# Another order of the work of all five engines, small loads issued first, and sixteen more matmuls on the identity

## The chip, the cores and the metric

One Trainium2 chip, all 8 of its cores. Each core takes 4 of the 32 images and texts and runs the same program on its own data; the cores exchange nothing. The metric is the device time in microseconds (us) of the slowest core.

## What is computed

An image branch, a text branch, and three further stages on the two joined (cut to what matters here):

```python
# image: 16x16 patches, projected to 128, a class token and positions added: 197 rows
h = concat([cls, patches(x) @ conv_w + conv_b]) + pos_embed
for i in range(4):                                   # DEPTH
    y = layernorm(h) * ln1_w[i] + ln1_b[i]
    q, k, v = heads(y @ qkv_w[i] + qkv_b[i])         # 8 heads of 16
    h = h + softmax(q @ k.T / 4) @ v @ proj_w[i] + proj_b[i]
    y = layernorm(h) * ln2_w[i] + ln2_b[i]
    h = h + gelu(y @ fc1_w[i] + fc1_b[i]) @ fc2_w[i] + fc2_b[i]
# text: a tree position for each of the 77 tokens, from a queue walk over the tokens, times powers of p
X[t] = concat(onehot(side), X[parent][:-2]);  text = X * p ** arange(128)
# joined: 274 rows; layernorm, attention with normalised q and k, an MLP of 512,
# then layernorm and a mixture of 8 experts of which each row takes the best 2
```

The inputs `x` (32, 3, 224, 224) and all weights are float32.

## The kernel before

Each core's four images run through four layers, so there are 16 **items** (`i = 4 * layer + image`), pipelined by hand: while item `i` has its scores taken for the softmax, item `i + 1` has its row maxima taken, and item `i - 1` goes through its MLP. The work is cut into small functions, called units here (`scores(i, u)`, `scores_for_max(i, u)`, `maximum(i, u)`, and so on), each of which belongs to one engine, waits on semaphores, and raises one. `build_program` then lists, for SP, POOL, DVE, ACT and PE, every unit in the order in which that engine runs it. These five lists are what sets the order of the work: an engine that waits in one unit holds back all that stand behind it.

The opening is what the prediction speaks of most. PE first runs 26 matmuls on the identity (`wake_up`, L342). Then come the patch projections: `embed(n, c)` is half of image `n`, 8 matmuls at L355, in records of two passes each. ACT copies the right halves of the patches beforehand (`right_halves`, L191). DVE adds the position (`add_position`, L324), and takes statistics (L611, L615); POOL takes the reciprocal root (`first_rstd`, L558 to L561); DVE normalises (`first_norm`, L623); PE turns (`turn_first`, L819); ACT scales (`first_scaled`, L725); PE projects to queries and keys (`project_in`, L832). ACT and DVE split the result into a high and a low part (L734, L630), and SP's DMAs stack these into `qst` and `kst` (`stack_high`, `stack_low`, L527 and L534). The first matmul that reads the stacks is `scores_for_max(0, 0)` (L792).

Beside it runs the text branch. ACT issues the load of the tokens (`load_tokens`, L164), as it does those of the positions (`load_positions`) and of the small per-layer vectors (`load_small`, L169 to L171). `query_key_biases_by_side` (L176) is ACT's first use of the latter, and stands in ACT's list before the tokens' load. `walk_tokens` on DVE (L258 to L274, 16 small steps) does the queue walk, and PE's `spread_tokens` (L373, L377) waits for its end. `tree_matrices` on DVE (L288 to L298) and six `tree_round`s on PE (L389, L396) do the rest. `powers_of_p` is 15 tiny DVE steps, `zero_keys` two DVE copies into `kst`, `first_turned_weights` four DVE copies (L310) of the first layer's weights, for which SP loads 192 KB (`load_first_qkv`, L452).

`stay_active(count)` issues `count` matmuls of the identity on itself into a bank that nobody reads; each shows as two records of L342. Before the change there are 3, ahead of `project_in(0)`.

In the layers, `values(i, c, what)` (L809) sums the softmax's numerators and denominators, and `project_out(i)` (L851) needs them divided: Ln and Exp on ACT (L712, L716), then a product on DVE (L655).

```python
    def stay_active(count):
        for k in range(count):
            pe.matmul(C.bank[2][:, 0:D], C.ident[:, :], C.ident[:, :], start=True, stop=True)
```

## Time and profile before

| what | us |
|---|---|
| median of 3 runs | 357.78 (357.17 to 358.11) |
| the profiled execution, its own time | 358.9 |
| its span on the slowest core (core 2) | 357.1 |
| spans of the other seven cores | 349.1 to 353.2 |
| PE busy on the slowest core | 325.1 (91%) |
| DVE, ACT, POOL busy | 264.5, 211.9, 111.3 |

A span runs from a core's first instruction to its last; the profiled execution's own time is 1.8 us more than the longest of them. PE in the profile is TensorE, DVE VectorE, ACT ScalarE, POOL GpSimd, SP the queue that issues most DMAs. The "clock" is the granted clock of TensorE as a share of 2.4 GHz; it has two levels, 0.5 (1.2 GHz) and 1.0. In a row of the timeline the first number is the start, the second the duration, both in us, and in brackets stands how long the engine had been idle before, and what ended that.

### The profile page before, as it was taken

What the parts mean: (1) busy time and instruction counts of PE and PEld (TensorE: products, weight loads), DVE (VectorE), ACT (ScalarE), POOL (GpSimd) and SP (SyncE); (2) the same over time, 40 slices, a digit from 0 to 9 for tenths busy, and PEclk for the clock granted to TensorE, in tenths of its full rate; (3) what the DMA queues carried; (4) which work ended last, traced back from release to release, by engine and by line L of the source; (5) the groups of instructions that cost most, each with busy time, mean ns of one, the idle gap of its engine ahead of it and who ended that gap; (6) DMA issues with size and microseconds to landing.
All of it is one profiled execution on the core that took longest, in us unless ns stands there. A gap on an engine that the chain in (4) does not pass through costs nothing.

```text
span 357.1 us, 8187 instructions; the slowest of 8 cores (349.1 to 357.1 us)
## 1 busy us (share of the span) xinstructions
PE 325.1 (91%) x2937; PEld 267.6 (75%) x2937; DVE 264.5 (74%) x936; ACT 211.9 (59%) x432; POOL 111.3 (31%) x199
## 2 busy tenths in 40 slices
PE   7959999898998999999889988989889899999994
PEld 7849896766776676767767766866677799998994
DVE  6064657776786788768777886887875799999993
ACT  1314424777976997988678866755725345434341
POOL 8110211222251315452452141665472605010000
PEclk9977999999999999999999999999999999999999
DMA  7991552344515311121112111000000303041400
GB/s 119 138 140 30 160 164 88 137 125 95 176 35 141 92 60 41 42 71 46 38 59 69 48 49 46 3 4 3 0 0 17 113 3 126 14 132 18 127 18 16
DMA packets 31404, 24.98 MB, mean 70 GB/s; under 512 B 6135, under 2 KB 30045, under 8 KB 30851
## 3 DMA queue, kind: packets, MB, share of 16 engines
q1 hardware_dynamic: 30891, 24.28, 26.6%
q8 instruction: 23, 0.38, 0.5%
q10 hardware_dynamic: 472, 0.17, 0.3%
q14 instruction: 18, 0.15, 0.2%
HBM read 14.01 MB, written 0.60 MB: 41 GB/s over the span
## 4 chain that ended last, share of the span: by engine, by line
PE 40%; issue 24%; POOL 13%; DVE 10%; DMA 6%; ACT 3%; SPq 3%; ACTq 0%; POOLq 0%; DVEq 0%
PE bank L1467 7%; PE bank L1476 7%; PE bank L355 5%; DVE att_xm L677 3%; PE bank L1227 3%; DMA emb_tok<-in_x_txt_dram 3%; POOL att_rm L569 3%; POOL h L584 2%; POOL att_rs L561 2%; PE bank L809 2%; SPq L534 2%; DMA emb_small<-in_L_tok_qkv_b_dram 2%; POOL prep_ew_lo L592 2%; PE bank L1220 1%; PE bank L792 1%
## 5 line engine op out<-in xcount | busy, mean ns | idle before, releaser
L601 DVE TENSOR_REDUCE att_negm<-bank 99x2 f32<-99x394 f32 x128 | 68.3, 559 | 11.0 <-PE bank L792 10.5
L707 ACT ACTIVATE att_E<-bank 99x396 f32<-99x396 f32 (+1 forms) x128 | 58.8, 499 | 12.8 <-PE bank L780 10.2
L792 PE MATMUL bank<-kst,qst 112*99 112x396 f32 x128 | 48.0, 397 | 6.3 <-DMA kst<-att_parts 3.6
L780 PE MATMUL bank<-qst,kst 114*99 114x198 f32 (+1 forms) x256 | 47.2, 278 | 0.5 <-ACT att_E L707 0.2
L780 PEld LDWEIGHTS bank<-qst,kst 114*99 114x99 f32 (+1 forms) x256 | 35.6, 165 | 5.3 <-ACT att_E L707 1.9
L792 PEld LDWEIGHTS bank<-kst,qst 112*99 112x99 f32 x128 | 20.2, 164 | 17.7 <-DVE att_negm L601 7.6
L558 POOL TENSOR_TENSOR att_ve<-att_mv,eps 99x2 f32<-99x2 f32 x16 | 3.4, 212 | 91.0 <-DVE att_mv L615 91.0
L809 PE MATMUL bank<-att_E,vblk 98*32 98x198 f32 (+1 forms) x512 | 27.9, 335 | 0.2
L809 PE MATMUL bank<-att_E,oblk 98*32 98x198 f32 (+1 forms) x512 | 27.8, 334 | 0.0
L355 PE MATMUL bank<-emb_w,emb_img 112*98 112x128 f32 x128 | 24.1, 346 | 0.9 <-DMA emb_w<-in_L_tok_conv_w_dram 0.9
L1428 ACT ACTIVATE tail_mid_hi<-layers_fc 128x548 fp32r<-128x548 f32 x21 | 13.8, 659 | 16.9 <-DVE layers_fc L1380 14.9
L355 PEld LDWEIGHTS bank<-emb_w,emb_img 112*98 112x98 f32 x128 | 22.8, 264 | 1.2 <-DMA emb_w<-in_L_tok_conv_w_dram 1.1
L623 DVE TENSOR_SCALAR att_xn<-h,att_mv,att_rs 99x128 f32<-99x128 f32 x32 | 12.5, 431 | 14.3 <-POOL att_rs L561 14.3
L1467 PE MATMUL bank<-tail_u_hi,prep_ew_hi 128*128 128x274 f32 x64 | 20.9, 326 | 0.0
L754 ACT ACT_TABLE_LOAD x16 | 20.5, 1283 | 0.3
L747 ACT ACT_TABLE_LOAD x16 | 20.5, 1283 | 0.3
L1380 DVE SCALAR_TENSOR_TENSOR layers_fc<-bank,tail_eb,tail_spread 128x274 f32<-128x274 f32 x42 | 19.7, 496 | 0.6 <-PE bank L1467 0.3
L809 PEld LDWEIGHTS bank<-att_E,vblk 98*32 98x32 f32 (+1 forms) x512 | 14.2, 109 | 7.6 <-issue 1.8
L809 PEld LDWEIGHTS bank<-att_E,oblk 98*32 98x32 f32 (+1 forms) x512 | 14.9, 109 | 6.5 <-issue 2.5
L566 POOL TENSOR_TENSOR att_vm<-att_mm,eps 99x2 f32<-99x2 f32 x16 | 3.3, 208 | 52.4 <-DVE att_mm L669 52.0
L1476 PE MATMUL bank<-tail_mid_hi,prep_ew_hi 128*128 128x274 f32 x64 | 19.2, 300 | 0.0
L876 PE MATMUL bank<-layers_fc,att_mid 128*99 128x128 f32 x128 | 17.4, 279 | 1.6 <-ACT att_mid L752 1.4
(220 smaller groups left out, 826.3 us busy)
## 6 DMA issues: line engine op xcount, KB each, us to landing
qst<-att_parts SPq DMA_DIRECT2D x48, 99.0 KB, 2.6
kst<-att_parts SPq DMA_DIRECT2D x96, 49.5 KB, 2.3
tail_spread<-weights_dram SPq DMA_DIRECT2D x4, 1096.0 KB, 5.8
emb_img<-in_x_dram SPq DMA_DIRECT2D x9, 196.0 KB, 8.6
tail_ew<-in_L_ffn_w_dram SPq DMA_DIRECT2D x1, 1024.0 KB
tail_ew<-in_L_ffn_w_dram SPq DMA_DIRECT2D x2, 512.0 KB
emb_img<-in_x_dram SPq DMA_DIRECT2D x6, 98.0 KB, 6.2
layers_w_qkv<-in_L_tok_qkv_w_dram SPq DMA_DIRECT2D x1, 576.0 KB
```

The costliest lines, as they stand in the source:

```text
L355: mm = pe.matmul(patch_bank[0:TP, c * D:(c + 1) * D], img[n % BUFS][:, 7 * c:7 * c + 7, x:x + PT * (GRID - 1) + 1:PT], w[:, x, :], start=( ...
L601: dve.tensor_reduce(negm[p][:, c_, g::PAIRS], src, AX.X, ALU.max, negate=True).then_inc(maxed, 1)
L707: act.activation(E[c_][0:nk, g, :, :], score_bank[u % 2][0:nk, 0:2 * NTP].rearrange("p (j t) -> p j t", j=2), ACT.Exp, scale=HD ** -0.5).t ...
L747: act.preload_act_table_set("gelu_and_others")
L754: act.preload_act_table_set("natural_log_exp_and_others")
L780: mm = pe.matmul(score_bank[u % 2][0:nk, j * NTP:(j + 1) * NTP], kst[q4][0:GUARD + 2, j, g, c_ * CP:c_ * CP + nk], qst[q4][0:GUARD + 2, g, :],
L792: pe.matmul(max_bank[u % 2][0:CP, 0:2 * NTP], qst[q4][0:GUARD, g, c_ * CP:(c_ + 1) * CP], kst[q4][0:GUARD, :, g, :], start=True, stop=True ...
L809: mm = pe.matmul(pv_bank[32 * g:32 * g + 32, what * NTP:(what + 1) * NTP], lhs, E[c_][0:nk, g, j, :], start=(c_ == 0 and what == 0 and j = ...
L876: mm = pe.matmul(out_bank[0:CP, c_ * D:(c_ + 1) * D], mid[p][:, f, c_ * CP:(c_ + 1) * CP], C.fc2[:, l, f, :], start=(f == 0), stop=(f == 1))
L1380: dve.scalar_tensor_tensor(out=scaled[x % 3][:, f, :], in0=hidden_bank[f][:, 0:S], scalar=C.eb1[:, e, f:f + 1], in1=spread[n % 2][:, e, :] ...
L1467: mm = pe.matmul(hidden_bank[f][:, 0:S], C.ew1s[wp][:, e, f * 128:(f + 1) * 128], us[n % 2][xp][:, :], start=(m == 0), stop=(m == 2))
L1476: mm = pe.matmul(sum_bank[:, 0:S], C.ew2s[wp][:, e, f, :], mid[x % 3][xp][:, f, :], start=False, stop=(e == NE - 1 and f == 1 and m == 2))
```

## The change

Four things, in one edit:

- **Identity matmuls.** `stay_active` runs 5 ahead of `turn_first(0)`, 6 (it was 3) ahead of `project_in(0)`, and 8 ahead of `scores_for_max(0, 0)`: 19 in place of 3.
- **Loads.** ACT issues the tokens first, then the positions, then the small vectors, and does its first copies of the image before it uses the small vectors. SP issues the 192 KB of the first layer's weights behind image 1 and no longer ahead of everything. In SP's list the second item's high parts also pass the first item's guard row (`store_guard(0)`).
- **Two waits on POOL.** `first_rstd(i)` and `second_rstd(i)` wait for POOL's own previous result before they overwrite its input.
- **All five lists** are the same units in another order, from the first unit to nearly the last. No unit is added or dropped.

```diff
@@ first_rstd, second_rstd @@
         pool.wait_ge(var, 2 * i + 2)
+        if i >= 1:
+            pool.wait_ge(rstd, i)
...
         pool.wait_ge(var2, 2 * i + 2)
+        if i >= 1:
+            pool.wait_ge(rstd2, i)
@@ scores_for_max @@
+        if i == 0 and u == 0:
+            M.stay_active(8)
@@ turn_first @@
+        if i == 0:
+            M.stay_active(5)
@@ project_in @@
         if i == 0:
-            M.stay_active(3)
+            M.stay_active(6)
@@ the lists of SP and PE, two places of many @@
-                load_first_qkv(sp, C, A)
                 M.load_convolution(1)
...
                 L.values(9, 1, 1)
+                L.project_out(9)
...
```

Three places of the lists. First, ACT at its start, before (`emb_tok` holds the tokens, `emb_small` the small vectors, `emb_img_49` is the buffer of image 0):

```order
L171 DMA emb_small<-in_L_tok_qkv_b_dram 4x384
L181 DMA emb_pos<-in_L_tok_pos_embed_dram 98x2x128
L182 DMA emb_conv_bias<-in_L_tok_conv_b_dram 98x128
L183 DMA emb_conv_bias<-in_L_tok_cls_token_dram 1x128
L185 DMA emb_pos<-in_L_tok_pos_embed_dram 1x128 x2
L176 ACTIVATE emb_by_side<-emb_small 4x128 x2
L164 DMA emb_tok<-in_x_txt_dram 4x77
L165 DMA emb_pw<-in_L_txt_p_dram 77x1
L191 ACTIVATE emb_img_49<-emb_img_49 48x98x8 x2
```

and the same place now:

```order
L164 DMA emb_tok<-in_x_txt_dram 4x77
L165 DMA emb_pw<-in_L_txt_p_dram 77x1
L181 DMA emb_pos<-in_L_tok_pos_embed_dram 98x2x128
L182 DMA emb_conv_bias<-in_L_tok_conv_b_dram 98x128
L183 DMA emb_conv_bias<-in_L_tok_cls_token_dram 1x128
L185 DMA emb_pos<-in_L_tok_pos_embed_dram 1x128 x2
...
L171 DMA emb_small<-in_L_tok_qkv_b_dram 4x384
L191 ACTIVATE emb_img_49<-emb_img_49 48x98x8 x2
L176 ACTIVATE emb_by_side<-emb_small 4x128 x2
```

The tokens' load no longer stands behind an instruction that waits for the small vectors, which are now the last to be issued.

Second, PE from `embed(1, 0)` to the first matmul on the stacks, before:

```order
L355 MATMUL bank<-emb_w,emb_img_50 98x128 x8
L819 MATMUL bank<-ident,att_xn 128x99 x2
L389 MATMUL bank<-emb_X,emb_Q 77x2 x4
...
L342 MATMUL bank<-ident 128x128 x3
L832 MATMUL bank<-att_yT,layers_w_turned 128x198 x2
L355 MATMUL bank<-emb_w,emb_img_50 98x128 x8
L389 MATMUL bank<-emb_X,emb_Q 77x4 x4
...
L355 MATMUL bank<-emb_w,emb_img_51 98x128 x8
L792 MATMUL bank<-kst,qst 99x396
```

and now (lines behind L560 are numbered up to 8 higher: L827 is `turn_first`, L840 `project_in`, L798 `scores_for_max`):

```order
L355 MATMUL bank<-emb_w,emb_img_50 98x128 x8
L342 MATMUL bank<-ident 128x128 x5
L827 MATMUL bank<-ident,att_xn 128x99 x2
L342 MATMUL bank<-ident 128x128 x6
L840 MATMUL bank<-att_yT,layers_w_turned 128x198 x2
L355 MATMUL bank<-emb_w,emb_img_50 98x128 x8
L389 MATMUL bank<-emb_X,emb_Q 77x2 x4
...
L355 MATMUL bank<-emb_w,emb_img_51 98x128 x16
L827 MATMUL bank<-ident,att_xn 128x99 x2
L342 MATMUL bank<-ident 128x128 x8
L798 MATMUL bank<-kst,qst 99x396
```

Three tree rounds stood ahead of the first matmul on the stacks, and now one does; the second image's turn now comes ahead of it.

Third, DVE between the statistics of image 0 and its normalisation. Before, L623 `att_xn` followed L615 at once. Now:

```order
L619 BN_AGGR att_mv<-att_st 99x2 x2
L288 COPY emb_cols<-bank 77x12
L291 TENSOR_TENSOR emb_P<-bank,emb_cols 77x308
L293 TENSOR_TENSOR emb_Q<-bank,emb_cols 77x308
L297 TENSOR_SCALAR emb_X<-emb_cols 77x4 x2
L252 CAST kst<-emb_guard 128x792 x2
L310 COPY layers_w_turned<-layers_w_qkv 128x64 x4
L627 TENSOR_SCALAR att_xn<-h,att_mv,att_rs 99x128 x2
```

The tree matrices, a zeroing of keys and the turned weights now come between them, and `walk_tokens` and `powers_of_p` come ahead of image 0's position.

## Rows read from the trace of the kernel before

**Rows 1.** Spans and granted clocks of cores 1, 2, 3 and 5.

```profile
core 1: 350.5 us, clock 0.990
core 2: 357.1 us, clock 0.984
core 3: 353.2 us, clock 0.977
...
core 5: 349.1 us, clock 0.997
```

**Rows 2.** Busy by stretch, core 2: PE, PEld, DVE, ACT, POOL; clock, DMA share, GB/s.

```profile
12.00:25.00 13.00, 8.72 (x58) 8.42 (x59) 4.49 (x27) 3.51 (x4) 0.52 (x2) 0.87 1.11 138
```

**Rows 3.** Busy by stretch, core 1.

```profile
12.00:25.00 13.00, 13.00 (x100) 12.60 (x100) 9.03 (x50) 4.16 (x6) 0.91 (x2) 0.87 1.08 141
25.00:60.00 35.00, 32.42 (x277) 27.31 (x276) 21.44 (x70) 17.31 (x41) 4.59 (x9) 1.00 0.48 141
...
100.00:300.00 200.00, 186.12 (x1784) 146.55 (x1785) 154.14 (x592) 135.39 (x283) 80.79 (x130) 0.99 0.16 47
300.00:340.00 40.00, 39.99 (x298) 37.37 (x297) 38.30 (x115) 17.58 (x33) 1.05 (x2) 1.00 0.28 69
```

**Rows 4.** Timeline of core 2, opening.

```profile
8.77 0.43 ACT L176 ACTIVATE emb_by_side<-emb_small 4x128 f32<-4x128 f32 x1 [6.75 <-DMA emb_small<-in_L_tok_qkv_b_dram]
8.78 0.26 ACTq L164 DMA_DIRECT2D emb_tok<-in_x_txt_dram  x1
...
19.11 0.19 DVE L258 CAST emb_tf<-emb_tok 4x77 f32<-4x77 int32 x1 [7.47 <-DMA emb_tok<-in_x_txt_dram]
22.60 0.58 DVE L310 COPY layers_w_turned<-layers_w_qkv 128x64 f32<-128x64 f32 x4
22.71 0.52 PE L373 MATMUL bank<-ident,emb_tf 4*77 4x4 f32 x3 [4.18 <-DVE emb_tf L274]
...
30.02 1.63 PE L342 MATMUL bank<-ident 128*128 128x128 f32 x6
31.44 1.06 PE L832 MATMUL bank<-att_yT,layers_w_turned 128*128 128x198 f32 x4
...
42.17 0.43 PE L792 MATMUL bank<-kst,qst 112*99 112x396 f32 x1
```

**Rows 5.** Timeline of core 1, PE, opening.

```profile
19.23 3.55 PE L355 MATMUL bank<-emb_w,emb_img 112*98 112x128 f32 x16
22.61 0.34 PE L819 MATMUL bank<-ident,att_xn 99*128 99x99 f32 x2
...
23.24 0.91 PE L342 MATMUL bank<-ident 128*128 128x128 f32 x6
23.98 0.84 PE L832 MATMUL bank<-att_yT,layers_w_turned 128*128 128x198 f32 x4
...
28.14 0.28 PE L389 MATMUL bank<-emb_X,emb_Q 77*77 77x4 bf16 x4 [0.68 <-DVE emb_X L330]
...
28.59 2.93 PE L355 MATMUL bank<-emb_w,emb_img 112*98 112x128 f32 x16
...
34.49 0.43 PE L792 MATMUL bank<-kst,qst 112*99 112x396 f32 x1
...
50.82 0.43 PE L792 MATMUL bank<-kst,qst 112*99 112x396 f32 x1 [0.48 <-DVE att_negm L601]
...
56.58 0.61 PE L792 MATMUL bank<-kst,qst 112*99 112x396 f32 x2 [0.80 <-DMA kst<-att_parts]
```

**Rows 6.** Timeline of core 1, DVE, opening.

```profile
20.73 0.16 DVE L288 COPY emb_cols<-bank 77x12 f32<-77x12 f32 x1
...
21.91 1.04 DVE L252 CAST kst<-emb_guard 128x792 fp32r<-128x792 f32 x2
```

**Rows 7.** Timeline of core 1 in the layers, from a last sum to its output projection.

```profile
186.60 0.85 PE L809 MATMUL bank<-att_E,oblk 98*32 98x198 f32 x16
...
188.71 0.68 PE L851 MATMUL bank<-layers_w_proj,att_oT 128*99 128x128 f32 x4
```

More of the change, by code:

```diff
@@ L1615, in _ @@
                 L.store_guard(15)
-                for u in range(0, 3):
-                    X.spread_shares(u)
+                X.spread_shares(0)
+                X.spread_shares(1)
                 X.store(0)
+                X.spread_shares(2)
                 X.spread_shares(3)
@@ L1757, in _ @@
+                L.first_norm(1)
+                M.add_position(2)
+                L.first_statistics(2)
+                M.zero_keys(2)
+                L.maximum(0, 0)
+                L.first_norm(2)
+                for u in range(1, 4):
+                    L.maximum(0, u)
+                M.copy_known(1)
+                for u in range(4, 7):
+                    L.maximum(0, u)
+                L.low_parts(1)
+                L.maximum(0, 7)
+                L.values_with_bias(0)
                 M.copy_known(2)
-                M.add_position(2)
@@ L1877, in _ @@
                 L.second_norm(6)
+                L.maximum(8, 3)
                 L.low_parts(9)
-                for u in range(3, 7):
+                for u in range(4, 7):
                     L.maximum(8, u)
@@ L2065, in _ @@
-                X.top_two(2)
-                X.scale_hidden(1, 1, 0)
+                for u in range(5, 8):
+                    X.low_hidden(0, u)
+                X.top_two(2)
+                X.scale_hidden(1, 0, 0)
+                X.shares(2)
+                X.scale_hidden(1, 0, 1)
+                X.scale_hidden(1, 1, 0)
+                X.expert_residual(0)
+                X.low_rows(2)
                 X.scale_hidden(1, 1, 1)
-                X.shares(2)
-                X.expert_residual(0)
@@ L2177, in _ @@
                 L.first_scaled(3)
-                L.exponential(1, 0)
-                L.exponential(1, 1)
+                for u in range(0, 4):
+                    L.exponential(1, u)
                 L.high_parts(3)
-                for u in range(2, 6):
+                for u in range(4, 7):
                     L.exponential(1, u)
@@ L2189, in _ @@
                 L.exponential(2, 0)
+                L.exponential(2, 1)
                 L.first_scaled(4)
-                L.exponential(2, 1)
                 L.exponential(2, 2)
+                L.exponential(2, 3)
                 L.high_parts(4)
-                for u in range(3, 7):
+                for u in range(4, 7):
                     L.exponential(2, u)
@@ L2227, in _ @@
                 L.exponential(5, 0)
+                L.exponential(5, 1)
                 L.first_scaled(7)
-                L.exponential(5, 1)
                 L.exponential(5, 2)
+                L.exponential(5, 3)
                 L.high_parts(7)
-                for u in range(3, 7):
+                for u in range(4, 7):
                     L.exponential(5, u)
@@ L2363, in _ @@
                 J.copy_m(1)
-                for u in range(0, 3):
+                for u in range(0, 4):
                     J.hidden(0, u)
@@ L2467, in _ @@
-                L.project_in(2)
+                L.scores_for_max(1, 2)
+                L.scores_for_max(1, 3)
                 L.scores(0, 4)
+                L.scores_for_max(1, 4)
+                L.scores(0, 5)
+                L.scores_for_max(1, 5)
+                L.scores(0, 6)
+                L.scores_for_max(1, 6)
+                L.scores(0, 7)
+                L.scores_for_max(1, 7)
                 L.values(0, 0, 0)
+                L.turn_maxima(1)
                 L.values(0, 0, 1)
-                for u in range(0, 3):
-                    L.scores_for_max(1, u)
@@ L2499, in _ @@
-                L.turn_second(0)
-                L.values(1, 0, 0)
-                L.scores_for_max(2, 5)
+                L.project_in(3)
+                L.scores_for_max(2, 3)
+                L.scores(1, 4)
+                L.values(1, 0, 0)
+                L.scores(1, 5)
+                L.scores(1, 6)
+                L.scores_for_max(2, 4)
+                L.turn_second(0)
+                L.scores_for_max(2, 5)
+                L.project_values(2)
+                pe.wait_ge(L.lo, 8)
@@ L3033, in _ @@
                 X.first_layer(2, 0, 1)
+                X.second_layer(1, 5)
                 X.first_layer(2, 1, 0)
-                for u in range(5, 8):
-                    X.second_layer(1, u)
+                X.second_layer(1, 6)
+                X.second_layer(1, 7)
                 X.first_layer(2, 1, 1)
```

853 lines of the change are left out of this document (409 added, 444 removed).

## The prediction

> **What bounds the kernel now.** I read the spans by core first, because the metric is the slowest core's. Core 2 takes 357.1 us, core 3, the next, 353.2, and core 5 349.1 [rows 1]: 3.9 us hang on one core, so the first question is what core 2 does that the others don't. The busy time by stretch answers where. Between 12 and 25 us PE is busy for 8.72 of 13 us on core 2 and for all 13.00 on core 1 [rows 2, 3]. The timeline of core 2 says why [rows 4]. ACT waited for the small vectors until 8.77 us, and only then, at 8.78, issued the load of the tokens. They were in use at 19.11, 10.3 us later; DVE had stood idle for them for 7.47 us with image 0's position queued behind, and PE idle for 4.18 us until 22.71, behind the walk over the tokens. The first matmul on the stacks starts at 42.17 us on core 2 and at 34.49 on core 1 [rows 4, 5]. That is a lag of 7.7 us, of which 6.6 are left in the spans.
>
> Elsewhere PE is the bound. On core 1 it is busy for 13.00 of 13, then 32.42 of 35, 186.12 of 200, and 39.99 of 40 us [rows 3]. So an added matmul on PE costs its own time, except where it fills a wait, and in the last stretch an order has nothing to win. The 14 us of idle between 100 and 300 us are spread over the items.
>
> The clock of TensorE is at half for part of the opening: the mean over 12 to 25 us is 0.87 on core 1 and on core 2 [rows 2, 3], while core 5 has 0.997 over its whole span, and the shortest span [rows 1].
>
> **The change part by part.**
>
> *Tokens first.* The load is issued at about 0.8 us in place of 8.78, ahead of the other small ones. Even at the 10.3 us of core 2 it lands at 11.1; the walk takes 3.5 (19.11 to 22.60 [rows 4]) and ends at 14.6. PE came to its end at 18.5 on core 2 (22.71 - 4.18 [rows 4]), and nothing moves that to before 17. So the 4.18 us are gone, and core 2 falls in with the others. What is late next is not one core but PE's own work. The slowest core then is one like core 3: 357.1 - 3.9 = 353.2 us of span. I take all 3.9 and not 6.6, because others stay where they are.
>
> *Small vectors last.* Thirteen loads are now issued in a row on ACT's queue, at 0.26 us for the one shown [rows 4] and somewhat more for larger ones: the last at an estimated 5.8 us. ACT's copies of image 0 now stand ahead of their first use, and on PE the whole of `embed(0, 1)`. Cost nothing, covered by the image; without that cover see the rivals.
>
> *First weights behind image 1.* The bytes ahead of their end are those that are ahead of image 1's end now, and image 1 is in and copied by 19.23, when its first half starts on PE [rows 5]; DVE turns them at about 21.5. Cost nothing. Image 1 lands a little earlier, but PE comes to it no sooner, being busy without a gap from 12 us [rows 3].
>
> *Waits on POOL.* Each waits for the instruction that POOL itself finished an item before: nothing. SP's one exchange of guard and high parts: the guard's first reader now stands behind image 3, nothing.
>
> *The opening on core 1, with the new lists.* Up to the start of `embed(1, 0)` PE has the same units ahead, so that stays at 19.23, and its end at 22.61 [rows 5]. DVE meanwhile does the tree matrices (20.73 to 21.91, so 1.2 us [rows 6]) from 19.3, keys for 1.04 [rows 6], the turned weights for 0.58 [rows 4] and the normalisation for another 0.6 (an estimate by those): ready at 22.7. The price of an identity matmul is (23.98 - 23.24) / 3 = 0.247 us at full clock [rows 5], and (31.44 - 30.02) / 3 = 0.473 at half clock on core 2 [rows 4]. I take the first, because on core 1 the clock has just risen there. Five of them reach 23.85, so the turn comes 1.1 us after its input and 1.2 later than now: a tenth is cover. The turn takes 0.3, six more reach 25.6, and `project_in(0)` starts there and not at 23.98: 1.6 late. With `embed(1, 1)` it takes 3.5 (23.98 to 28.14 less the wait of 0.68 [rows 5]), to 29.1. One tree round is 28.59 - 28.14 = 0.45 [rows 5]; the 0.68 us that PE waits ahead of it goes, because its input is long there. Two halves of image 2 take 5.45 (34.49 - 28.59, less one round [rows 5]), the second image's turn 0.3, the eight identity matmuls 1.98: the first matmul on the stacks starts at 37.3, 2.8 us later than now. By then two tree rounds more are still to be done than before (0.9) and one turn less (0.3). Together 3.4 us late.
>
> *What comes back.* `project_in(1)` and `project_in(2)` now stand earlier among the maxima, so the stacks of the next items are loaded sooner. On core 1 the waits of 0.80 and 0.48 us at the matmuls on the stacks [rows 5] are what that can take away: 1.3. I take both. The bounds of the whole opening: 0 if all sixteen hide in waits; at half clock up to 19 x 0.473 - 3 x 0.247 = 8.3 for the identities, with the 0.9 and the 0.3 as above, less 0.7 and 1.3 of waits: 6.9. I take 3.4 - 1.3 = 2.1, by the rows of core 1, which are those of an undisturbed core.
>
> *Layers and tail.* The other lists differ by one to three places per item. I found no place with a long wait, and two that pull in opposite directions: `project_out(9)` and `project_out(11)` now follow their last sums at once or after one unit, `project_out(10)` does no longer. A projection that follows at once waits for Ln, Exp and a product: 188.71 - 186.60 less the 0.85 of the sum, 1.3 us [rows 7]. I cost this stage at 0, between -3 (a fifth of the 14 idle us) and +3 (two such waits more, and some).
>
> *Sum.* 353.2 + 2.1 = 355.3 us of span. The profiled execution is 1.8 us above its longest span, and the median of the runs shown 1.1 below the profiled one: 355.3 + 1.8 - 1.1 = **356.0 us**, 1.8 below 357.78.
>
> *A rule weighed against this.* Core 1 has `embed(1, 0)` at 3.55 us and a later half image at 2.93 [rows 5], with the clock partly at half until 25 us [rows 3]. The Trainium skill (TensorE: Matmul & The Clock Gate, Part 1: The HAM clock gate) says that the clock is gated to half when the array has lately been little used and returned when it is busy. By that rule identity matmuls in place of waits would keep the clock at 2.4 GHz, and the sum would be that of the first rival, not the one above. On core 1 the trace only half agrees: its clock fell while PE was busy for 13.00 of 13 us, in the small matmuls of the text, and those stay where they are.
>
> **The rivals.**
>
> *The identities hold the clock, and nobody is slow: 351.9 us.* Core 5 is the case with full clock throughout, 349.1. With the same 2.1 for the opening and 0.7 for the run: 351.9. For: core 5's 4 us below core 3, whose clock is the lowest, 0.977. Against: what PE did before the clock fell on core 1, the text's small matmuls just ahead of `embed(1, 0)`, is untouched, and half clock later on (0.99 between 100 and 300 us on core 1 [rows 3]) is out of their reach. 18%.
>
> *Slower: the identities are run at half clock.* The first eleven stand right behind the text's small matmuls, where cores 1 and 2 have half clock. If it returns only after `scores_for_max(0, 0)`, nineteen cost 0.473 - 0.247 = 0.226 more each, 4.3 us together: 360.3 us. With eight of them at half clock the time passes 357.8. For: on core 2 the three were run at 0.473. Against: the density is higher than before. 17%.
>
> *The new order waits in the layers.* Two output projections that come at once, at 1.3 us each: 358.6; one: 357.3. 13%.
>
> *The tokens come in time, but the small vectors are now the late ones.* ACT stood idle for them for 6.75 us on core 2 [rows 4]; with the tokens' 10.3 under way from 5.8 they land at 16.1. ACT's two steps of 0.43 [rows 4] and the class token's take an estimated 1.9, to 18.0, and image 0's position, wanted from about 17.1 on a core like core 1, is 0.9 late: 356.9. 8%. That the change doesn't do what it says is this one: the late load only changes its name.
>
> *My forecast* has the remaining 44%, with a range of its own from 354.3 to 357.7.
>
> **How the numbers follow.** A measurement can tell about 0.3% here, 1.07 us: faster is below 356.7, slower above 358.9. Faster: four fifths of my case (0.35) and the first rival (0.18) = 0.53. Same: the rest of mine (0.09), most of the layers' case (0.10), the small vectors' (0.06) = 0.25. Slower: 0.22. The range from 351.5 to 360.4 takes in the first rival and the half-clock one, with 2 in 10 left out for an order of the layers that is better or worse than its 3 us.
>
> **What would show it.** Right: no core more than 2.5 us above the median of the cores; DVE's first step of the walk before 9 us on every core; PE without a wait of over 1 us at L373; the first matmul on the stacks at 36.5 to 38 us on all cores. Its sixteen additional identities show in L342 as 90 records in place of 58. Wrong: a core that still stands out; the first matmul on the stacks before 35 us (the identities hid in waits) or after 39 (half clock); PE idle between 100 and 300 us off 14 by more than 3 us, which would make the layers' order, and not the opening, the cause.

## The result: 8 us slower, on every core

| | before | changed |
|---|---|---|
| median of 4 runs each, us | 357.48 (356.99 to 358.11) | 365.60 (363.56 to 367.72) |
| ratio, 95% interval | | 1.0236 (1.0193 to 1.0279) |
| slowest core of the profiled execution | 357.1 (core 2) | 365.9 (core 2) |
| its other seven cores | 349.1 to 353.2 | 358.7 to 361.3 |

The forecast was 356.0 with a range to 360.4; the time lies outside it. Spans and clocks of the changed kernel, for [rows 1]:

```profile
core 0: 360.8 us, clock 0.980
core 1: 359.0 us, clock 0.983
core 2: 365.9 us, clock 0.972
core 3: 358.8 us, clock 0.984
core 4: 361.3 us, clock 0.979
core 5: 360.3 us, clock 0.970
```

Not one core is slow here, but all of them. To see where, I cut each core's span at two marks that both kernels have, the table load that ACT does ahead of `hidden(0)` and ahead of `hidden(15)`. They are these rows of ACT, here the changed kernel's core 1 (start, duration):

```profile
65.43 1.28 ACT L751 ACT_TABLE_LOAD   x1
...
249.12 1.28 ACT L751 ACT_TABLE_LOAD   x1
```

The same for all kernels of this study, as means over the eight cores of the profiled execution. "Mean span" is the mean over the cores and the runs, with that of the kernel before in the same comparison in brackets (its own level moved between comparisons by up to 2 us). In some executions the cores of one die show a lower granted clock and take some per cent longer; these are left out of the ratios and mean spans. "Long issues" counts, for each core, those of the 144 stacking DMAs that SP took over 0.75 us to issue, where the median is 0.59.

| kernel | ratio (95% interval) | mean span | opening | layers | last stretch | long issues |
|---|---|---|---|---|---|---|
| before | | | 64.6 | 181.7 | 106.0 | 3.6 |
| **changed** | 1.0236 (1.0193 to 1.0279) | 360.6 | 65.0 | 184.6 | 111.0 | 11.6 |
| opening_new | 1.0051 (1.0021 to 1.0080) | 355.7 (352.1) | 65.2 | 185.3 | 106.0 | 9.4 |
| layers_new | 1.0109 (1.0046 to 1.0172) | 356.1 (352.1) | 65.7 | 185.6 | 105.9 | 6.6 |
| tail_new | 1.0170 (1.0113 to 1.0227) | 358.2 (352.1) | 64.8 | 181.5 | 111.3 | 3.4 |
| tokens_first | 1.0071 (1.0022 to 1.0119) | 354.4 (352.1) | 66.8 | 181.5 | 106.0 | 3.5 |
| tokens_ahead | 0.9987 (0.9949 to 1.0025) | 352.1 (352.5) | 62.6 | 182.4 | 105.9 | 3.8 |
| ids_only | 1.0159 (1.0044 to 1.0273) | 356.5 (351.4) | 67.2 | 183.1 | 105.9 | 9.1 |
| opening_no_ids | 1.0033 (0.9992 to 1.0075) | 355.2 (352.5) | 67.4 | 181.5 | 106.0 | 4.4 |
| new_no_ids | 1.0333 (1.0239 to 1.0427) | 363.7 (352.5) | 67.4 | 184.9 | 110.7 | 6.4 |
| more_at_wake_up | 1.0243 (1.0165 to 1.0322) | 363.3 (352.5) | 73.7 | 183.1 | 106.0 | 8.3 |
| opening_sp_old | 1.0282 (1.0182 to 1.0381) | 360.9 (351.4) | 70.7 | 183.5 | 105.9 | 8.3 |
| tail_pool_old | 1.0063 (1.0017 to 1.0110) | 352.6 (351.4) | 63.5 | 181.8 | 107.2 | 3.4 |
| tail_pe_old | 1.0851 (1.0754 to 1.0948) | 381.7 (351.4) | 64.7 | 181.3 | 136.2 | 3.3 |
| layers_pool_old | none (two runs) | 351.9 (350.7) | 62.9 | 182.2 | 105.9 | 6.4 |
| layers_sp_old | 1.0123 (1.0076 to 1.0170) | 354.3 (350.7) | 63.9 | 183.9 | 105.9 | 5.9 |
| new_pool_tail_old | 1.0174 (1.0113 to 1.0234) | 356.3 (350.7) | 65.7 | 183.9 | 107.4 | 11.0 |
| new_pool_old | 1.0103 (1.0063 to 1.0142) | 355.6 (351.8) | 65.0 | 183.2 | 107.3 | 11.4 |
| pool_alone | 1.0386 (1.0302 to 1.0470) | 363.4 (351.8) | 63.7 | 184.1 | 115.0 | 3.9 |
| best_try | 1.0023 (0.9982 to 1.0064) | 350.8 (350.7) | 62.8 | 182.0 | 105.9 | 3.3 |

So the changed kernel lost 0.4 us in the opening, 3.0 in the layers and 5.0 in the last stretch. The last stretch is the cleanest column: with the lists of before it is 105.9 or 106.0 in every kernel. The layers are less sharp: kernels that have before's lists there and before's number of matmuls in the opening show 181.3 to 182.4.

### The last stretch after the change

DVE's rows of `expert_norm(0)` and `(1)` on core 1, three normalisations each (L1079 is L1071 of before):

```profile
264.64 2.35 DVE L1079 TENSOR_SCALAR layers_b_v<-h,joint_mv,joint_rs 99x128 f32<-99x128 f32 x3
266.91 0.84 DVE L1079 TENSOR_SCALAR tail_ew<-h,joint_mv,joint_rs 99x128 f32<-99x128 f32 x3
...
280.50 2.34 DVE L1079 TENSOR_SCALAR layers_b_proj<-h,joint_mv,joint_rs 99x128 f32<-99x128 f32 x3
```

POOL at the same time, `add_attention(1)`, then `(2)`:

```profile
264.75 1.09 POOL L1064 TENSOR_TENSOR h<-h,tail_ew 99x384 f32<-99x384 f32 x1
265.92 0.99 POOL L1066 TENSOR_TENSOR h<-h,tail_b 99x384 f32<-99x384 f32 x1
...
280.66 1.03 POOL L1064 TENSOR_TENSOR h<-h,tail_ew 99x384 f32<-99x384 f32 x1 [0.27 <-DVE tail_ew L1126]
281.77 0.99 POOL L1066 TENSOR_TENSOR h<-h,tail_b 99x384 f32<-99x384 f32 x1
```

PE behind it (in brackets its wait), and PE's busy time and clock in two slices:

```profile
267.04 0.46 PE L1170 MATMUL bank<-ident,layers_b_v 99*128 99x99 f32 x3 [1.86 <-DVE layers_b_v L1079]
...
282.90 0.46 PE L1170 MATMUL bank<-ident,layers_b_proj 99*128 99x99 f32 x3 [1.09 <-DVE layers_b_proj L1079]
```

```profile
265.00:270.00 5.00, 2.87 (x18) 2.20 (x17) 3.84 (x15) 1.50 (x5) 1.83 (x2) 0.85 0.00 0
270.00:275.00 5.00, 5.00 (x26) 3.83 (x25) 2.65 (x18) 2.58 (x9) 0.00 (x0) 0.80 0.01 2
```

What is to be seen: the same three DVE instructions take 0.84 us at 266.91, when POOL is done, and 2.35 at 264.64, when POOL works beside them. POOL itself is hardly slower (1.09 and 0.99). PE waits for DVE, the clock falls, and on core 1 the next matmuls run partly at 1.2 GHz (0.85 and 0.80 of full; on core 5 the clock is 0.71 and 0.61 in these slices, and before it is 1.00 on both). Over the whole last stretch TensorE is at half clock for 7.9 us, where it was for 1.4 (means over the cores). Half of the 6.5 us more is lost, so by this estimate 3.2 of the 5.0 us are the clock.

Before, the first group took 0.85 and `add_attention(1)` came 1.8 us later. The second group met `add_attention(2)` already then, but for one of POOL's two additions only (1.60 us):

```profile
259.92 0.85 DVE L1071 TENSOR_SCALAR layers_b_v<-h,joint_mv,joint_rs 99x128 f32<-99x128 f32 x3
260.10 0.86 POOL L1028 TENSOR_TENSOR joint_rs<-joint_ve,half 99x3 f32<-99x3 f32 x1
...
261.75 0.99 POOL L1056 TENSOR_TENSOR h<-h,tail_ew 99x384 f32<-99x384 f32 x1
...
273.75 1.60 DVE L1071 TENSOR_SCALAR layers_b_proj<-h,joint_mv,joint_rs 99x128 f32<-99x128 f32 x3
275.09 1.71 POOL L1058 TENSOR_TENSOR h<-h,tail_b 99x384 f32<-99x384 f32 x1
```

These rows also bound the effect. Not all work of POOL holds DVE: its root of 99x3 at 260.10 ran beside the first group, which took its usual 0.85. And it can be POOL that is held: at 275.09 its second addition took 1.71 us for what takes 0.99, and the third normalisation of DVE, recorded 0.07 us earlier, was not held. In the changed kernel the third normalisation of the group also starts 0.07 us ahead of that addition, and there it is DVE that is held; which of the two gets its way is not to be read from the recorded starts.

The Trainium skill (SBUF — State Buffer, SBUF: two separate sides) says that DVE and GpSimd share one pair of ports to SBUF, that it is an exclusive lock and not a shared bandwidth, and that of a GpSimd instruction and a DVE instruction in a two-port mode (or with two SBUF inputs) the one that starts first has the pair for its whole length and the other is blocked. By that rule the trace agrees: 1.5 us of block on DVE for 2.1 of POOL's work here, and 0.7 us of block on POOL at 275.09 before.

### The opening after the change

Core 1's busy time for [rows 3], then core 2's for [rows 2]:

```profile
12.00:25.00 13.00, 11.48 (x80) 10.90 (x79) 8.07 (x26) 4.28 (x6) 4.97 (x11) 0.87 1.07 147
25.00:60.00 35.00, 34.13 (x304) 30.02 (x305) 19.15 (x61) 15.44 (x35) 5.84 (x15) 1.00 0.45 124
...
100.00:300.00 200.00, 183.56 (x1763) 142.04 (x1763) 155.50 (x573) 135.69 (x284) 77.63 (x130) 0.99 0.16 46
```

```profile
12.00:25.00 13.00, 12.40 (x83) 11.82 (x82) 7.44 (x22) 4.25 (x6) 4.97 (x11) 0.87 1.13 153
```

Core 2's first step of the walk, for [rows 4], is at 2.52 us and no longer at 19.11. PE of core 1, for [rows 5]:

```profile
19.08 3.69 PE L355 MATMUL bank<-emb_w,emb_img 112*98 112x128 f32 x16
22.56 1.39 PE L342 MATMUL bank<-ident 128*128 128x128 f32 x10
25.41 0.39 PE L827 MATMUL bank<-ident,att_xn 99*128 99x99 f32 x2 [1.46 <-DVE att_xn L627]
25.64 1.53 PE L342 MATMUL bank<-ident 128*128 128x128 f32 x12
27.00 0.84 PE L840 MATMUL bank<-att_yT,layers_w_turned 128*128 128x198 f32 x4
...
36.66 1.97 PE L342 MATMUL bank<-ident 128*128 128x128 f32 x16
38.39 0.42 PE L798 MATMUL bank<-kst,qst 112*99 112x396 f32 x1
```

And DVE of core 1 between the statistics and the normalisation, for [rows 6], with the first of POOL's rows beside it (`fill_stacks`, nine memsets from 19.77 to 23.9, which the change put behind `first_rstd(0)`):

```profile
19.97 3.50 DVE L297 TENSOR_SCALAR emb_X<-emb_cols 77x4 bf16<-77x4 f32 x2
20.11 4.25 DVE L252 CAST kst<-emb_guard 128x792 fp32r<-128x792 f32 x2
24.28 0.56 DVE L310 COPY layers_w_turned<-layers_w_qkv 128x64 f32<-128x64 f32 x4
24.77 0.59 DVE L627 TENSOR_SCALAR att_xn<-h,att_mv,att_rs 99x128 f32<-99x128 f32 x2
```

```profile
19.77 0.76 POOL L230 MEMSET qst<- 128x792 f32 x1
20.47 0.53 POOL L231 MEMSET vblk<- 99x512 f32 x1
```

Before, the two tiny instructions ahead of the keys took 0.23 us:

```profile
21.77 0.23 DVE L297 TENSOR_SCALAR emb_X<-emb_cols 77x4 bf16<-77x4 f32 x2
```

By these rows it is the same mechanism, though no run has tested this place by itself. DVE is held at L297 from 19.97 to 23.45 us, where POOL's memsets leave their first gap. The 4.25 us of the keys' zeroing are counted from 20.11 and overlap that wait; what is left of them, 0.9 us, is no more than the 1.04 of [rows 6]. Together the two took 1.2 us before (21.77 to 22.95) and take 4.3 now (19.97 to 24.36), and those 3.1 us are what makes the normalisation start at 24.77.

### The profile page after: what moved, and what is told of

Same layout as the page of the kernel before. It is cut to its first block, busy times and chain, and to the rows that moved or that the text cites. A ratio compares the mean times of both kernels' runs of the same rounds, so it can differ in the third digit from the quotient of the medians.

```text
span 365.9 us, 8282 instructions; the slowest of 8 cores (358.7 to 365.9 us)
## 1 busy us (share of the span) xinstructions
PE 334.1 (91%) x2969; PEld 274.7 (75%) x2969; DVE 271.9 (74%) x936; ACT 211.0 (58%) x432; POOL 110.2 (30%) x199
## 4 chain that ended last, share of the span: by engine, by line
PE 45%; issue 22%; POOL 12%; DVE 12%; DMA 3%; ACT 3%; SPq 2%; POOLq 0%; DVEq 0%
PE bank L1475 6%; PE bank L1484 5%; PE bank L355 5%; PE bank L815 4%; PE bank L1235 3%; PE bank L1228 3%; PE bank L798 2%; POOL att_rm L573 2%; PE bank L784 2%; DMA emb_img<-in_x_dram 2%; POOL h L580 2%; POOL h L588 2%; POOL prep_ew_lo L596 2%; POOL att_rs L563 2%; PE bank L884 2%
## 5 line engine op out<-in xcount | busy, mean ns | idle before, releaser
L798 PE MATMUL bank<-kst,qst 112*99 112x396 f32 x128 | 48.1, 398 | 8.5 <-DMA kst<-att_parts 7.4
L784 PE MATMUL bank<-qst,kst 114*99 114x198 f32 (+1 forms) x256 | 46.3, 279 | 0.6 <-DMA qst<-att_gmax 0.3
L798 PEld LDWEIGHTS bank<-kst,qst 112*99 112x99 f32 x128 | 20.4, 165 | 19.5 <-DMA kst<-att_parts 11.2
L560 POOL TENSOR_TENSOR att_ve<-att_mv,eps 99x2 f32<-99x2 f32 x16 | 3.7, 232 | 87.1 <-DVE att_mv L619 87.1
L1388 DVE SCALAR_TENSOR_TENSOR layers_fc<-bank,tail_eb,tail_spread 128x274 f32<-128x274 f32 x42 | 20.1, 498 | 3.5 <-PE bank L1475 3.2
L1475 PE MATMUL bank<-tail_u_hi,prep_ew_hi 128*128 128x274 f32 x64 | 21.8, 340 | 0.2 <-DVE layers_fc L1388 0.2
L1475 PE MATMUL bank<-tail_u_lo,prep_ew_hi 128*128 128x274 f32 x64 | 19.0, 297 | 0.0
L1475 PE MATMUL bank<-tail_u_hi,prep_ew_lo 128*128 128x274 f32 x64 | 19.0, 297 | 0.0
```

The lines of the kernel that those rows point to most:

```text
L784: mm = pe.matmul(score_bank[u % 2][0:nk, j * NTP:(j + 1) * NTP], kst[q4][0:GUARD + 2, j, g, c_ * CP:c_ * CP + nk], qst[q4][0:GUARD + 2, g, :],
L798: pe.matmul(max_bank[u % 2][0:CP, 0:2 * NTP], qst[q4][0:GUARD, g, c_ * CP:(c_ + 1) * CP], kst[q4][0:GUARD, :, g, :], start=True, stop=True ...
L1388: dve.scalar_tensor_tensor(out=scaled[x % 3][:, f, :], in0=hidden_bank[f][:, 0:S], scalar=C.eb1[:, e, f:f + 1], in1=spread[n % 2][:, e, :] ...
L1475: mm = pe.matmul(hidden_bank[f][:, 0:S], C.ew1s[wp][:, e, f * 128:(f + 1) * 128], us[n % 2][xp][:, :], start=(m == 0), stop=(m == 2))
```

## The experiments

Each list was cut at two places where both kernels have done the same units: opening (PE up to `values(0, 1, 1)`), layers (up to `mlp_up(15)`), last stretch. A kernel takes each piece of each engine's list from before or from the change.

**opening_new, layers_new, tail_new: which piece.** Edits: one of the three pieces new on all engines, the others as before; the loads, POOL waits and 19 identities belong to the first.

> The new kernel's opening alone: its five lists up to the sums of item 0 (PE up to values(0, 1, 1), DVE up to attention_residual(0)), its loads, its POOL waits and all 19 identities; behind that the lists of before. If my sum was right (straggler gone -3.9, opening +2.1) the kernel takes 354 to 357 us, below before. If the loss sits in the opening (identities at half clock), it takes 360 or more and all cores are late at the first softmax already. If it sits in the later lists, the time is 353 to 357 and the spans of the cores are within 3 us of each other.

> The opening and the last stretch of before; only the lists between them (item 1 to the MLP of item 15) are the new ones. The layers theory (new waits there, seen as +3.0 us between the first and the last item's hidden()) expects 360 to 362 us with core 2 still the straggler. The rival, that the layers only looked longer because the items came in from a later opening, expects 357 to 358.

> The opening and the layers of before; only the last stretch, behind the MLP of item 15, has the new lists. The tail theory (expert_norm(0) meets POOL's add_attention(1), PE waits, and the clock falls to half) expects +4 to +6 us, 361 to 364, with half clock on all cores between 260 and 275 us. The rival, that the tail was slow only by what reached it from the layers (another arrival of its inputs), expects 357 to 359 and full clock there.

The tail loses its 5.3 us by itself, on all cores. The layers lose 3.9 by themselves. The opening costs 0.6 in its own stretch and 3.7 in the layers, whose lists are those of before: none of my theories had that. In these layers PE waits 5.1 us for the stacks in place of 2.9, and is at half clock for 3.8 us in place of 0.4 (means over the cores); half of the latter difference, 1.7, and the 2.2 of waits are about the 3.7. The three do not add up in the layers (3.7 and 3.9 alone, 3.0 together).

**tokens_first, tokens_ahead: the late tokens.**

```diff
@@ tokens_first, ACT @@
-M.load_small(); M.load_positions(); M.query_key_biases_by_side(); M.load_tokens(); M.right_halves(0)
+M.load_tokens(); M.load_positions(); M.load_small(); M.right_halves(0); M.query_key_biases_by_side()
@@ tokens_ahead, ACT @@
-M.load_small(); M.load_positions(); M.query_key_biases_by_side(); M.load_tokens(); M.right_halves(0)
+M.load_small(); M.load_positions(); M.load_tokens(); M.query_key_biases_by_side(); M.right_halves(0)
```

> The kernel before with one edit: ACT issues the tokens' load first, then positions, then the small vectors, and the by-side copy comes behind the first image's right halves. By the prediction core 2 falls in with the others and the time falls by up to 3.9 us, to 353 to 355 us. The rival, that another core or the small vectors are late in its place, expects 356 to 358.

> The kernel before with one unit moved: ACT issues the tokens' load ahead of the copy that waits for the small vectors; nothing else stands elsewhere. It takes out the late tokens without the wait of PE's turn_small for the small vectors that the first such run brought in. If late tokens set the time, the slowest core falls by up to 3.9 us, to 353 to 355. If the slowest of eight cores is slow by chance (its granted clock), the mean span falls by 1 us at most and the time stays within 356 to 358.

The first made it slower: in PE's list of before `turn_small` stands ahead of the second half of image 0, and now waited for the copy of the small vectors, with the clock at 0.62 from 16 to 24 us behind it (0.79 before):

```profile
14.98 0.50 PE L366 MATMUL bank<-ident,emb_small 4*128 4x4 f32 x6 [0.82 <-ACT emb_by_side L176]
```

The second is clean: seven cores reach `hidden(0)` at 61.3 to 62.5 us. Yet the time is the same, 0.9987. The reason is in the runs: of the 15 of the kernel before in the first comparison, the slowest core was 1, 1, 5, 5, 3, 7, 4, 4, 6, 4, 2, 1, 1, 6, 1, and on the median it stood 4.0 us above the median core of its own run. Core 2 of the profiled execution was one draw of that. Over these 120 spans the correlation with the granted clock is -0.87, at 2.8 us for 0.01 of clock.

**ids_only, opening_no_ids, new_no_ids: the identities.** The edit of ids_only; the other two are its reverse in the kernel with the new opening and in the changed one.

```diff
@@ turn_first(0), project_in(0), scores_for_max(0, 0) @@
+            M.stay_active(5)
-            M.stay_active(3)
+            M.stay_active(6)
+            M.stay_active(8)
```

> The kernel before with the sixteen further identity matmuls (5, 6 and 8 in place of 0, 3 and 0) and nothing else. If they cost their own time at full clock, the first matmul on the stacks is up to 16 x 0.247 = 4.0 us later and the median span of the cores rises by 3 to 4 us; at half clock by up to 7.6; if they fill waits, by 0 to 1; if they hold the clock, the cores get shorter and their granted clocks rise. If the layers behind them also get longer (as they did behind the whole new opening, by 3.7 us with their lists unchanged), it is the shift in time itself that does it.

> The new opening again (its lists, loads and POOL waits, layers and last stretch of before), but with 0, 3 and 0 identity matmuls as before in place of 5, 6 and 8. The identities alone cost 5.0 us as a mean over the cores' spans and the whole new opening 3.5, so by the difference the order and the loads alone are worth -1.5: the mean span should be 350 to 351, below before's, the long DMA issues of SP 3 to 5 for each core and the layers 182. If instead the new order of the opening has a cost of its own, the mean span stays above 353.

> The changed kernel with 0, 3 and 0 identity matmuls in place of 5, 6 and 8; everything else is as changed. If the parts add up, it gains 5 us by the mean over the cores' spans: 355 to 356 in place of 360.6, with 5 us or more of tail and layers left as the price of the order. If the layers' loss is the order's own, hidden(0) to hidden(15) stays at 184 to 185; if it is the shift by the identities, it falls to 182 or 183.

In the kernel before, the sixteen cost 5.0 us: 2.6 in the opening and 1.5 in the layers, the rest between runs. In the changed kernel they bring about 2.8: without them it is 11.2 us above before, with them 8.4. Those are two comparisons whose intervals overlap, but the opening alone shows 2.4 of it (67.4 against 65.0), and so does the run with the new opening (67.4 against 65.2). From its first rise on, TensorE is at half clock for 14.5 us of the opening without them and for 4.3 with them, as means over the cores; in the kernel before, where they fill no wait, it is 6.8 without and 8.1 with. Without them PE of core 1 waits 2.64 us for the same late normalisation, and its clock is 0.72 from 24 to 30 us, where it is 1.00 with them (core 5: 0.52 and 0.94):

```profile
24.00:30.00 6.00, 4.81 (x25) 4.77 (x25) 1.14 (x7) 2.87 (x5) 0.00 (x0) 0.72 0.32 62
```

So they hold the clock through a wait that the new order made. The trace agrees there with the rule of the Trainium skill weighed in the prediction (TensorE: Matmul & The Clock Gate, Part 1: The HAM clock gate). My sum of parts (-1.5 for the order of the opening) was wrong: order and identities are not to be added.

**more_at_wake_up: long issues.** In ids_only SP's list is untouched, yet its long DMA issues went from 3.6 to 9.1 for each core. They fall at nearly fixed places of PE's list: on core 6 of ids_only, from 60 us on, they are issued when PE has begun 486, 613, 732, 840, 967, 1338, 1597 and 1877 matmul records.

```diff
@@ wake_up @@
-        stay_active(26)
+        for k in range(42):
+            pe.matmul(C.bank[2][:, 0:79], C.ident[:, :], C.ident[:, 0:79], start=True, stop=True)
```

> The kernel before with 42 shorter identity matmuls (79 columns) in place of 26 of 128 columns at the start of PE: sixteen instructions more and the same number of columns, so no time of its own. In the runs so far the long DMA issues of SP fall about 128 matmul records of PE apart, and adding 16 matmuls moved them into the stacking DMAs. If that is the mechanism, this kernel too shows 8 to 11 of them for each core and layers of 183 us or more. If the added time moved them, it shows 3 to 5 and 181.7 as before.

The layers took 183.1 with 8.3 long issues, as in ids_only, and on core 6 they fall at nearly the same records (485, 610, 732, 840, 968 and 1338), 9 us later in time. The kernels with 16 more matmuls all have 8 to 12, whether they are 0.6 or 9 us later at `hidden(0)`. Those that are moved in time by -2 to +3 us with PE's count as before (tokens_first, tokens_ahead, opening_no_ids) have 3.5 to 4.4. So the count of PE's instructions moves them and not the time. The order counts too: the four kernels with the layers' new lists and before's count (layers_new, layers_pool_old, layers_sp_old, new_no_ids) have 5.9 to 6.6. That PE fetches instructions there is a guess that no run tests. One such issue in the run with the new opening, and the wait on PE at its end (1.06 us; none there before):

```profile
116.05 1.45 SPq L527 DMA_DIRECT2D qst<-att_parts  x1
...
120.46 0.43 PE L798 MATMUL bank<-kst,qst 112*99 112x396 f32 x1 [1.06 <-DMA kst<-att_parts]
```

The edit was not free, though, against what I wrote: the shorter matmuls took 0.213 us from record to record up to the last, at 20.8 us, on every core, and the opening became 9 us longer. Those of 128 columns before go from 0.213 to 0.112 (on core 1 at 8.72 us), when the clock first rises; in more_at_wake_up it had not risen by 20.8 us on any core.

**opening_sp_old, tail_pe_old: one list out of step.** The new opening with SP's old list; the new last stretch with PE's old list.

> The run with the new opening alone, again, but with SP's list of before. In that run the layers took 185.3 us from the first to the last hidden() in place of 181.7, with long DMA issues on SP (8 to 11 over 0.75 us for each core in place of 3 to 5). If SP's order of its first loads is what sets where the long issues fall, they go back to 3 to 5 and the layers to 182. If not, they stay at 8 or more and the layers at 184 to 186.

> The run with the new last stretch alone, but with PE's order there as before; POOL, DVE and ACT keep the new one. If PE's order is the cause of the 5 us, hidden(15) to the end takes 106 to 107 us. If the meeting of POOL and DVE is enough, it stays at 109 to 112, with half clock near 265 us.

Neither is a measure of its part. With SP's old list `store_guard(0)` stands ahead of `stack_high(1)`. On core 1 it was issued at 46.12 us, when the row maxima of item 0 were done, and the stacks of item 1 only from 46.95 on (40.00 in opening_new); PE waited 3.32 us for them, and `hidden(0)` came 5.5 us later on the mean of the cores. The long issues stayed (8.3), so SP's order doesn't set them. PE's old list against three new ones cost 25 us more. Orders of engines that hand work to one another can't be compared one at a time.

**tail_pool_old, layers_pool_old, layers_sp_old: whose list.** The new piece with one engine's old order. In the last stretch that is, on POOL:

```diff
@@ POOL, last stretch @@
-X.expert_rstd(0); J.add_attention(1); X.expert_rstd(1)
+X.expert_rstd(0); J.joint_rstd(3); J.one_over_query_norms(2); J.add_attention(1); X.expert_rstd(1)
```

In tail_new the two units stand ahead of `expert_rstd(0)`; a few more moves by one or two places are not shown.

> The run with the new last stretch alone, but with POOL's order there as before, so that add_attention(1) no longer starts together with expert_norm(0). If POOL and DVE in each other's way start the loss, expert_norm(0) takes about 0.85 us again in place of 2.35, PE no longer waits 1.9 us ahead of its turn, the clock stays full and hidden(15) to the end takes 106 to 107 us in place of 111.3. If PE's new order is the cause, it stays at 110 to 112.

> The run with the new layers alone, but with SP's order of before there (two loads of later weights again behind the stacks of item 6, the low part of item 10 again ahead of guard 9). PE waited for the stacking DMAs of kst for 6.4 us there against 2.9 before. If SP's moves make the layers longer, hidden(0) to hidden(15) falls from 185.6 to 183 or less and those waits to 4; if it is PE's own order, which asks for the stacks earlier, both stay within 0.7 us.

> The run with the new layers alone, but with POOL's order of before there. In the last stretch POOL's order was four fifths of the loss. If it is POOL's here too (its biases and roots late, or beside DVE's normalisations), hidden(0) to hidden(15) falls from 185.6 to 183 or less. If it is PE's order against the stacks, it stays at 185 to 186; a mismatch of the two orders may make it longer.

POOL's old order gives back 4.1 of the 5.3 us of the last stretch. Its rows show why; DVE, then PE, of core 1:

```profile
260.45 0.84 DVE L1071 TENSOR_SCALAR layers_b_v<-h,joint_mv,joint_rs 99x128 f32<-99x128 f32 x3
```

```profile
261.35 0.46 PE L1162 MATMUL bank<-ident,layers_b_v 99*128 99x99 f32 x3 [0.30 <-DVE layers_b_v L1071]
```

In the layers it gives back 3.4 of 3.9 (six of eight cores at 181.3 to 181.9), and SP's old order 1.7. Only two runs of layers_pool_old went into its mean span, so its reading rests on the trace. What POOL's order does there shows in two groups. PE's waits for the stacks, core 1, with layers_new first and layers_pool_old second (us in total, times, longest):

```profile
PE bank L792 <- DMA kst<-att_parts: 6.9, 7, 1.5
```

```profile
PE bank L792 <- DMA kst<-att_parts: 5.1, 6, 1.7
```

On the mean of the cores they are 2.9 before, 6.5 in layers_new, 4.7 with POOL's old order, 4.7 with SP's, and 6.4 in the changed kernel. TensorE is at half clock in the layers for 0.4, 5.5, 1.7, 1.3 and 4.7 us in the same five. And DVE's `second_norm` (`att_xm`) takes 13.75 us in the layers before, 14.79 in layers_new and the changed kernel, 13.75 with POOL's old order: here too DVE is held up beside POOL, by 1.0 us in all. How that becomes 3.4 us is argued from these figures and not taken apart by a run.

**new_pool_tail_old, new_pool_old, pool_alone: the cause in the changed kernel itself, and by itself.** POOL's list only, from its seventh unit on or in the last stretch: old in the changed kernel, then new in the kernel before.

> The changed kernel with one thing undone: POOL's order in the last stretch (behind final_affine(2)) as before. By the theory that POOL and DVE in each other's way make 4.1 of the 5 us of that stretch, also in the changed kernel, hidden(15) to the end takes 107 in place of 111.0 and the mean span falls by 4 us to 356 to 357. By the rival, that the later arrival of the stretch's inputs would bring the meeting back, it stays above 109.

> The changed kernel with POOL's list of before from its seventh unit to the end (layers and last stretch); the lists of PE, DVE, ACT and SP, the loads, the POOL waits and all 19 identities as changed. Undoing POOL's order gave 3.4 us back in the run with the new layers alone (185.6 to 182.2) and 4.1 in the last stretch. If POOL's list is the cause of most of the loss, the mean span falls from 360.6 to 353 or 354: layers 182 to 183, last stretch 107. If it only was so because the other lists were those of before, it stays above 357.

> The counterpart: the kernel before with the new list of POOL alone from its seventh unit to the end, and nothing else. If POOL's list is bad by itself, the layers take 184 to 185 and the last stretch 109 to 111, and the mean span is 5 us or more above before's. If it is bad only together with the other new lists, it stays within 2 us of before.

Undone in the last stretch of the changed kernel, it takes that from 111.0 to 107.4. Undone to the end, it leaves 3.8 of the 8.4 us, each against before in its own comparison (355.6 against 351.8). Alone in the kernel before, it costs 11.6: more than the whole change. `expert_norm(0)` takes 2.34 us and PE waits 1.80 there, `expert_norm(1)` 2.42 and 1.45, and behind each the clock is at half; core 1, after a wait that was 0.31 and 0.64 us before:

```profile
265.00:270.00 5.00, 5.00 (x15) 3.37 (x13) 2.95 (x21) 1.57 (x4) 0.00 (x0) 0.50 0.01 3
...
285.00:290.00 5.00, 5.00 (x18) 4.03 (x18) 2.78 (x19) 2.28 (x6) 0.00 (x0) 0.50 0.00 0
```

With the other new lists the last stretch takes 111.3, with POOL's alone 115.0, though PE waits for `expert_norm(0)` about as long in both (1.86 and 1.80 us). What the other lists soften is the time at half clock, 15.8 us with POOL's list alone and 8.5 in tail_new, on the mean of the cores; by which unit is open.

**best_try: does what was learnt beat the kernel before?** tokens_ahead, and `add_attention(2)` one unit later on POOL.

> A version made from what the runs showed: the kernel before with the tokens' load ahead of the small vectors' first use, and with POOL's add_attention(2) one unit later, so that it no longer meets expert_norm(1) (1.60 us there in place of 0.85, and 0.64 us of wait on PE behind it). Expected: hidden(15) to the end 105.3 in place of 106.0 and the mean span 0.5 to 1 us below before's; the slowest core stays a matter of the granted clock, so the median time falls by 0 to 1.5 us, which five rounds may or may not tell from nothing.

It doesn't: 1.0023 (0.9982 to 1.0064), and the last stretch stayed at 105.9. Nothing in this study beats the kernel before by more than its measurement can tell.

## Why the prediction was wrong, step by step

- **Tokens first, -3.9 us.** The mechanism was right: the walk starts at 2.52 us on every core, PE does `spread_tokens` on core 2 at 18.26 without a wait, and core 2 is at `hidden(0)` at 66.0 in place of 69.8. The size was wrong, it should have been about 0 (tokens_ahead: 0.9987): in 15 runs of the kernel before, seven different cores were the slowest. I read one execution's slowest core as a property of that core.
- **Small vectors last, first weights behind image 1: 0.** No wait of PE or DVE is put down to either in the changed kernel. The first holds only with PE's new list, as tokens_first showed.
- **The opening, +3.4 less 1.3.** On core 1 the first matmul on the stacks came at 38.39 against 37.3 forecast, and `hidden(0)` 3.4 us later (62.02 to 65.43) against 2.1. The identities cost what I took (1.97 us for eight, forecast 1.98). The step that was short is the normalisation, "ready at 22.7": it started at 24.77 and was ready at 25.36, because the matrices' last step and the keys' zeroing were priced from rows in which POOL stood still, and now stood beside its memsets (4.3 us for 1.2).
- **Waits on POOL, nothing.** The waits cost nothing that shows. But this was all that the prediction asked of POOL, and POOL's list was the cause of more than half of the loss (4.6 of 8.4).
- **Layers and last stretch, 0 between -3 and +3.** This is the step that failed. They cost 3.0 and 5.0 us: in the last stretch by POOL's additions beside DVE's normalisations (PE's two waits of 0.31 and 0.64 us on core 1 became 1.86 and 1.09) and the half clock behind them, in the layers by PE's waits for the stacks (2.9 us became 6.4) and half clock (0.4 us became 4.7). "In the last stretch an order has nothing to win" was true, and hid that it has something to lose. The two projections that come at once (rival three) did appear, at 1.26 and 0.85 us, for [rows 7]:

```profile
169.73 0.68 PE L859 MATMUL bank<-layers_w_proj,att_oT 128*99 128x128 f32 x4 [1.26 <-DVE att_oT L659]
```

  but others of that kind went, so that this wait is 2.0 us before and 2.2 now, on the mean of the cores. Searching the lists for PE's waits alone found the wrong place.
- **The rivals.** None ended here. Identities that hold the clock was half right, in the changed kernel only, where it hides a loss. Identities at half clock: the first ten records took 1.28 to 1.39 us on three cores, 2.00 and 2.08 on two, and 2.34 on three, where 2.4 is all at half clock; the other 28 ran at full clock on every core (1.53 and 1.97 us), so in part, and not with its 4.3 us.
- **The signs.** The walk before 9 us, `spread_tokens` without a wait and the 90 records of L342 came on every core. "No core more than 2.5 us above the median" failed (5.5). The first matmul on the stacks came at 37.0 to 39.0 us, on three cores later than the 38 that I had set. PE's idle time between 100 and 300 us was off by 2.6 (16.4 against 13.9), under the 3 that I had set, while the last stretch's loss lay almost whole inside that window (the first row of L1388, L1380 before, comes 36.2 us behind `hidden(15)` in place of 31.4, as a mean over the cores): matmuls at half clock count as busy. The gap between marks would have been the sign.
- **What stays open:** 3.8 us of the changed kernel with POOL's list undone, of which 1.3 are in the last stretch and 1.5 in the layers; there, how much is the long issues (11.4 for each core), and how much PE's new order against the stacks. TensorE's half clock in these layers is 4.7 us in place of 0.4, which alone would be 2.1; what brings it about is not shown.

## What to carry to other kernels

When a list is reordered, lay POOL's and DVE's instructions side by side in time as well as each engine's waits: where POOL's wide additions or memsets now meet DVE's scalings or copies from SBUF to SBUF, DVE can lose the length of POOL's work. Where PE then waits, the clock makes it a multiple: 2.0 us more of waits on core 1 became 5.0 us in the changed kernel, and 2.3 became 9.0 in pool_alone. Price a moved instruction by a row in which its new neighbours run. And before one core of eight is called the straggler, look at several executions: the slowest is a maximum over a scatter, and curing one core moves it little.

## What the runs showed of the hardware that I had not expected

- What holds DVE depends on both instructions. One normalisation of 99x128 (TENSOR_SCALAR, SBUF to SBUF) takes 0.34 us alone and beside POOL's roots of 99x3, 0.75 beside its work on 99x256, and 1.0 to 1.1 beside its additions of 99x384. DVE's statistics of the same tile take 0.28 us in all of these cases (all cores, changed kernel and before), and L293, which reads PSUM, 0.46 with a memset beside it and without. Once it was POOL that was held: 1.71 us for 0.99, on all eight cores of the kernel before.
- SP's issue of a stacking DMA takes 0.59 us, and 0.75 to 2.5 (median 1.3 in ids_only) at places that move with the number of PE's instructions. With sixteen matmuls more in the opening the layers took 1.4 to 1.5 us more (ids_only, more_at_wake_up), where PE's waits for the stacks grew by 0.8 and 1.2.
- Identity matmuls of 79 columns took 0.213 us from record to record for 18 us, and the clock did not rise, where those of 128 columns came down to 0.112.
